# A two-layer transformer on one core: another order of the pieces within a slot

### Which function is being tuned?

```python
x = x + _L0_attn_ref(_layernorm(x), ...)   # low-rank q and kv with biases, rope over 128, 16 heads of 8, full softmax
x = x + _L0_ffn_ref(_layernorm(x), ...)    # 8 experts, top 2 of softmax scores + bias, and 2 shared experts
x = x + _L1_attn_ref(_layernorm(x), ...)   # ternary weights, rms norm of q and k, 4 kv heads, causal, rms norm of the output
x = x + _L1_ffn_ref(_layernorm(x), ...)    # 6 experts, top 2 of sigmoids, normalized, and 1 shared expert
# an expert: h = silu(xt @ w1.T) * (xt @ w3.T);  y = y + gate[:, None] * (h @ w2.T)
```

### Which lines change?

Only the table changes: which half-round each piece is issued in. What is computed, the buffers and the transfers stay. In layer 1 both turns of the head outputs go from half-round 4 to 0; in layer 0 the second goes from 4 to 0. The statistics of the next input go from 3 and 2 to 1. The gates are turned and sent in half-round 31 instead of 25 and 26, and the steps that choose them stand further apart. Experts begin in pairs early (half-round 1 in layer 1, 6 and 7 in layer 0), pause, and go on from 23 or 24; the last of layer 0 ends in 31 instead of 29. In layer 1 query and key are turned in 22 and split in 23, both in 18 before. The split of the weights, once in the program, goes from 12 to 3.

```diff
 PLAN = dict(
     weights=(
-        {12: "w_split", 20: "w_ternary", 24: "w_turn"},),
+        {3: "w_split", 20: "w_ternary", 26: "w_turn"},),
     prepare=(
-        {3: "a_stats", 5: "a_norm", 8: "a_turn", 9: "a_latent", 13: "a_rope_k a_key a_split_k a_value",
-         15: "a_rope_q", 17: "a_query", 21: "a_split_q", 24: "a_norms", 27: "a_peak", 28: "a_flag", 31: "a_shift"},
-        {2: "a_stats", 5: "a_norm", 7: "a_turn", 9: "a_qkv", 11: "a_square", 13: "a_rms", 15: "a_rope",
-         17: "a_gain", 18: "a_transpose a_split_k a_split_q", 31: "a_shift"}),
+        {1: "a_stats", 2: "a_norm", 7: "a_turn", 10: "a_latent a_rope_k", 12: "a_key", 14: "a_split_k",
+         15: "a_value", 16: "a_rope_q", 18: "a_query", 23: "a_split_q", 28: "a_norms", 30: "a_peak",
+         31: "a_flag a_shift"},
+        {1: "a_stats", 5: "a_norm", 7: "a_turn", 10: "a_qkv a_square", 13: "a_rms", 16: "a_rope",
+         20: "a_gain", 22: "a_transpose", 23: "a_split_k a_split_q", 31: "a_shift"}),
     gather=(
-        {0: "f_out01", 4: "f_out23", 5: "f_turn f_project", 6: "f_stats", 8: "f_norm", 10: "f_split",
-         12: "f_logits", 14: "f_scores", 18: "f_choose0", 20: "f_choose1", 23: "f_choose2", 25: "f_gates"},
-        {4: "f_out01 f_out23", 6: "f_turn f_rms", 8: "f_project", 9: "f_stats", 11: "f_norm", 12: "f_split",
-         15: "f_logits f_scores", 18: "f_choose0", 21: "f_choose1", 24: "f_choose2", 26: "f_gates"}),
+        {0: "f_out01 f_out23", 6: "f_turn f_project", 7: "f_stats", 8: "f_norm", 10: "f_split",
+         12: "f_logits", 17: "f_scores", 20: "f_choose0", 24: "f_choose1", 28: "f_choose2", 31: "f_gates"},
+        {0: "f_out01 f_out23", 7: "f_turn f_rms", 8: "f_project", 9: "f_stats", 12: "f_norm", 16: "f_split",
+         18: "f_logits", 20: "f_scores f_choose0", 25: "f_choose1", 29: "f_choose2", 31: "f_gates"}),
     experts=(
-        {1: "x", 4: "x", 7: "x x", 14: "x x", 19: "x", 22: "x", 25: "x", 27: "x", 29: "x_last"},
-        {1: "x", 5: "x", 11: "x", 13: "x", 17: "x", 19: "x", 25: "x", 26: "x_last"}))
+        {1: "x", 3: "x", 6: "x", 7: "x", 13: "x x", 23: "x", 25: "x", 27: "x", 29: "x", 31: "x_last"},
+        {1: "x x", 10: "x", 12: "x", 15: "x", 24: "x", 26: "x", 29: "x_last"}))
```

### What did one profiled run look like?

One profiled execution on the slowest core, in us unless ns is written; L12 is line 12 of the kernel. 1 busy time (PEld: TensorE's weight loads), 2 busy tenths in 40 slices (PEclk: granted clock), 3 DMA queues, 4 the chain that ended last, 5 costly groups with the idle time before them and its releaser, 6 DMA issues.

```text
span 1183.4 us, 18241 instructions
## 1 busy us (share of the span) xinstructions
PE 954.5 (81%) x6622; PEld 452.3 (38%) x6629; DVE 748.8 (63%) x2220; ACT 566.1 (48%) x817; POOL 161.8 (14%) x136
## 2 busy tenths in 40 slices
PE   3668888888888888888889879797887879698966
PEld 1112233434343343343344344343434444344434
DVE  3485476565775657758476574775848485766574
ACT  1457655546555565655544334444444535344411
POOL 1000011021110111201112011110101111111122
PEclk9699999999999999998899789988899999999989
DMA  5210301213022130210403104022030404021102
GB/s 200 63 44 29 125 19 53 100 32 122 1 63 91 31 122 1 81 73 15 140 1 108 46 1 135 1 71 65 28 109 1 135 1 134 3 76 51 63 1 72
DMA packets 51943, 74.23 MB, mean 63 GB/s; under 512 B 3313, under 2 KB 49201, under 8 KB 49393
## 3 DMA queue, kind: packets, MB, share of 16 engines
q1 hardware_dynamic: 51824, 72.75, 19.1%
HBM read 55.47 MB, written 17.27 MB: 61 GB/s over the span
## 4 chain that ended last, share of the span: by engine, by line
PE 46%; DVE 32%; issue 10%; ACT 8%; DMA 3%; DVEq 0%; SPq 0%; POOLq 0%; POOL 0%; ACTq 0%
PE ps L966 10%; PE ps L1094 7%; PE ps L948 5%; PE ps L1072 4%; ACT prob L430 4%; DVE work L806 3%; PE ps L1074 3%; PE ps L1073 3%; DVE work L812 3%; PE ps L982 3%; PE ps L952 2%; PE ps L1050 2%; ACT work L484 2%; DMA x_in<-out 2%; DVE a_xn L563 1%
## 5 line engine op out<-in xcount | busy, mean ns | idle before, releaser
L430 ACT ACTIVATE prob<-ps 128x1024 f32<-128x1024 f32 (+3 forms) x512 | 421.3, 861 | 253.0 <-PE ps L952 134.4
L966 PE MATMUL ps<-prob,vals 128*32 128x512 f32 (+3 forms) x2048 | 247.8, 557 | 25.6 <-DVEq L702 14.7
L948 PE MATMUL ps<-q_st,k_st 32*128 32x512 f16 (+3 forms) x1024 | 147.6, 357 | 27.9 <-ACT prob L430 20.9
L806 DVE SCALAR_TENSOR_TENSOR work<-work,ps 128x512 f32<-128x512 f32 x136 | 93.3, 686 | 104.8 <-ACT work L484 103.2
L1094 PEld LDWEIGHTS ps<-down,work 128*128 128x128 f32 x1088 | 146.4, 199 | 26.4 <-issue 10.5
L484 ACT ACTIVATE work<-ps 128x512 f32<-128x512 f32 x136 | 81.3, 598 | 151.9 <-PE ps L1074 151.4
L1094 PE MATMUL ps<-down,work 128*128 128x128 f32 x1088 | 149.0, 284 | 1.0 <-POOL work L405 1.0
L1072 PE MATMUL ps<-f_hi,up_hi 128*128 128x512 f16 x272 | 112.1, 412 | 33.5 <-DVE vals L588 8.6
L405 POOL TENSOR_TENSOR work<-work 128x512 f32<-128x512 f32 x56 | 72.5, 1295 | 474.8 <-DVE work L812 474.8
L405 POOL TENSOR_TENSOR work<-work,gate_cols 128x512 f32<-128x512 f32 x56 | 72.2, 1289 | 416.7 <-DVE work L812 416.7
L1074 PE MATMUL ps<-f_hi,up_lo 128*128 128x512 f16 x272 | 111.0, 408 | 0.0
(11 more groups left out here) (181 smaller groups left out, 985.6 us busy)
## 6 DMA issues: line engine op xcount, KB each, us to landing
k_st<-k_rows SPq DMA_DIRECT2D x16, 512.0 KB, 4.0
q_st<-q_rows SPq DMA_DIRECT2D x16, 512.0 KB, 3.9
work<-g_rows SPq DMA_DIRECT2D x4, 2048.0 KB, 7.7
gate_cols<-g_rows SPq DMA_DIRECT2D x4, 2048.0 KB, 7.5
work<-g_rows SPq DMA_DIRECT2D x4, 1536.0 KB, 7.0
gate_cols<-g_rows SPq DMA_DIRECT2D x4, 1536.0 KB, 7.5
k_rows<-khi SPq DMA_DIRECT2D x32, 128.0 KB, 2.4
q_rows<-qhi SPq DMA_DIRECT2D x32, 128.0 KB, 2.9
```

Of the source, the lines that this page charges most:

```text
L430: A(prob[:, j % 3, 2 * half:2 * half + 2, q0:SEQ], ps[:, 2 * half:2 * half + 2, q0:SEQ], ACT.Exp, scale=SCORE_SCALE[layer]).then_inc(sems[ ...
L806: V.scalar_tensor_tensor(u[:, k % 2, :], th[:, k % 2, :], 1.0, ps[:, AB, :], ALU.add, ALU.mult).then_inc(a_read, 1)
L948: last = mm(ps[:, hh, q0:SEQ], k_st[head, own, g, kb * P:(kb + 1) * P], q_st[head, own, g, q0:SEQ], start=True, stop=not layer)
L966: last = mm(ps[32 * hh:32 * hh + 32, OB, q0:SEQ], vh, prob[:, j % 3, hh, q0:SEQ], start=kb == 0, stop=kb == NT - 1)
```

### How fast was the old version?

| | |
|---|---|
| time, median of 3 runs | 1189.23 us (1178.77 to 1194.06) |
| profiled execution, its own time | 1185.42 us |
| its span | 1183.4 us |
| TensorE busy | 954.5 us, 81% of the span |
| VectorE busy | 748.8 us, 63% |
| ScalarE busy | 566.1 us, 48% |
| GpSimd busy | 161.8 us, 14% |
| mean granted TensorE clock | 0.936 |
| the chain that ended last | PE 46%, DVE 32%, issue 10%, ACT 8%, DMA 3% |

### Did it help?

Slower: a run takes 3.6% more time than it did.

The changed kernel takes 1228.47 us, the median of 4 runs (1227.43 to 1231.9), against 1185.24 us before (1178.77 to 1194.06). The ratio is 1.0365, 95% interval 1.0286 to 1.0443: slower by 3.7%.

What follows compares the result with a forecast made beforehand. The prediction took TensorE, busy 81% of the span, to bound the kernel. From 1189 us it added 53 us for the late input and took off 26 us for shorter waits: 1216 us, range 1168 to 1262.

Steps and rivals of the forecast that it cites:

- main chain of causes: Gates in half-round 31 make x_in late; VectorE waits at the statistics, and TensorE meets that wait at the second expert.
- price of the late input: TensorE's loss: about 3 us in each of 6 layer 0 slots, 5 us in each of 7 layer 1 slots, 53 us.
- three places named for what comes back: Layer 1's shift (4.11 us at a slot's end), waits on the expert's first product (22.9 us) and the norm (20.1 us).
- the next input arrives late: At slot ends, x_in leaves together with gate rows, broadcast and store, and lands some 9 us into the next slot.
- the statistics in half-round 1: VectorE waits there in order ahead of the first expert; TensorE's second expert needs the banks VectorE has not read.
- a fallen clock for layer 1 alone: In layer 1, about 5 us lost in each of 7 slots, partly after a clock that fell.
- What the change gives back: Shorter TensorE waits at the shift, the expert's first product and the norm: 2 us from each of 13 slots, 26 us.
- The wait at the shift: At a layer 1 slot's end, TensorE held 4.11 us while query load and broadcast shared queues; only part returns.

### Why was the prediction right, and where its steps missed?

The prediction said 1216 us with 1168 to 1262, slower at 0.51. Measured were 1228.47 us. The direction and the main chain of causes held. The price of the late input was put too low, one of the three places named for what comes back did not give anything, and one wait was put down to the wrong cause.

**The main cause: the next input arrives late and VectorE waits for it ahead of the first experts.** The gates are turned in the last half-round, so gate rows, broadcast, store and input leave together (369.14 to 372.98 us in one slot) and the input lands after 8.47 us, well into the next slot; the prediction said some 9 us. VectorE then waits 67.4 us in all, 17.8 before. With the input load alone issued earlier and the changed table kept, the kernel took 1156.93 us, 71.5 us less. The same earlier load in the old table is worth 1.2%, 1.7% or 20 us at the end of the interval, so some 51 of the 71.5 us or more are the price of the late input in the new order. Moving only the gates late in the old table made the input late too and cost 4.5%, 1237.24 us.

**Why a wait of VectorE became one of TensorE.** The prediction said that the statistics in half-round 1 stand ahead of the expert whose banks TensorE needs. This held: TensorE's wait at an expert's first weights is 73.2 us, 7.8 before. With the statistics put back to half-rounds 3 and 2, and the norm of layer 0 to 5, that wait was 20.5 us and the kernel took 1175.64 us, though the input landed no earlier (7.5 us behind its issue at the median, 7.6 in the changed kernel). So 52.8 of the 71.5 us hang on the place of these pieces.

**The size of that term was wrong.** The prediction took 3 us in each of 6 slots of layer 0 and 5 us in each of 7 slots behind them, 53 us. The kernel with the early input and the changed one can be compared by the times at which they store the results: the gap is 34.3 us at the sixth result, the last before the slots in which both layers are in work (602.48 - 568.22), and 74.1 us seven slots later (1117.26 - 1043.19), about 5.7 us in a slot of either kind. The miss is mostly in layer 0, and the step that failed there is when TensorE meets the wait. The prediction had it reach half-round 3, with the second expert, about 9 us into the slot, when the input lands. In the layer 0 slot whose input load leaves at 372.98 us it had finished all work ahead of that expert at 378.61, 5.6 us behind the load; the input landed 8.5 us behind it, and VectorE needed another 2.3 us for the statistics and the first bank. So TensorE stood for 5.14 us, not 3, and then worked at the lower clock:

```profile
372.50:384.00 11.50, 5.20 (x35) 2.61 (x36) 4.36 (x20) 4.18 (x5) 0.00 (x0) 0.94 0.68 228
384.00:392.00 8.00, 7.16 (x34) 2.44 (x33) 4.76 (x19) 4.05 (x5) 0.00 (x0) 0.66 0.00 1
```

These are two stretches of that slot in the changed kernel: length, busy time of PE, PEld, DVE, ACT and POOL, granted clock, share and rate of the transfers. The clock is 0.94 up to the end of the wait and 0.66 in the 8 us behind it, a mix of the levels of 2.4 and 1.2 GHz. The Trainium skill, TensorE: Matmul & The Clock Gate, section "What's actually happening", says that the throttled state is the default and activity releases it; the trace agrees, with 0.38 us for a matmul before the wait and 0.61 behind it. Over the whole program TensorE is busy for 987.7 us in the changed kernel (mean granted clock 0.898) and 955.9 us with the early input (0.930), for the same matmuls. Of the 73.2 us between their spans, 31.8 are longer matmuls and 41.4 idle time; the wait at an expert's first weights alone is 50.7 us longer (73.2 against 22.5), and other waits are shorter. The prediction named a fallen clock for layer 1 alone and gave it no number. A wait of an engine whose clock depends on its activity has to be priced with what follows it.

**What the change gives back came near, in part by luck.** The prediction took 2 us from each of 13 slots, 26 us. The kernel with the input in time is 28.3 us faster than the kernel before by the medians (1185.24 - 1156.93). Part of that can be the earlier load and not the order: against the old order with the same earlier load the new one is faster by 1.1% (13 us) by the ratios, 2.2% by the medians. The places were mostly others than those named. With the input in time TensorE's wait on the norm fell from 20.1 to 1.8 us and the one on the expert's first product from 22.9 to 16.8, 24.4 us together. But the wait at the shift, from which a part was to return, rose from 14.7 to 25.1 us, and the one at the experts' first weights from 7.8 to 22.5, which takes back 25.1. The gain that is left is the sum of many small waits: all waits of TensorE together went from 223.2 to 194.0 us. It comes unevenly: 5.8 us by the first stored result, 12.1 by the sixth, and 23.7 by the eighth, where the slot with layer 0's experts and layer 1's attention shrank from 80.7 to 70.5 us.

**The wait at the shift had another cause.** The shift is a branch at a slot's end, which TensorE passes only when VectorE has reached its side of it. The prediction said that the query load was slowed by the broadcast and held it. In the kernel before that load never took more than 4.2 us, and in the slot quoted, where it left at 792.97 us, it was due to land by 797.2, when the broadcast had only been issued (797.16). What is late is VectorE's side of the branch: it took 6.80 us there. With the gates, and the steps that choose them, put back early in the changed table, the wait for the input fell to 15.6 us, but the waits at the shift rose from 24.9 to 45.2 us and the kernel took 1192.61 us, level with before. In the slots looked at, 6.4 us passed from VectorE's last work to TensorE's release with the broadcast in flight and 2.8 us without it, and the two transfers of the instruction queues came at 862 to 864.6 us in the first, 3 to 5.5 us after VectorE was free, and within 1.7 us in the second. That points to code of the branch loaded behind the broadcast; this was inferred from the times and not isolated. So in the new table the late gates are good for the shift and bad for the input, and of the kernels tried the one with late gates and an early input load is the fastest.

**Why the rows can't be judged one by one.** The experts' new row alone in the old table took 1256.99 us, 6.5% slower than before, with no late input; TensorE then waited 51.0 us for the norm ahead of the router, 20.1 before. In the changed table, with the input in time, the same row is part of a kernel that is faster than before.

### What carries over to other kernels?

When a piece that ends in a transfer is moved to the end of a stage, look at what is issued behind it in the same queue, and at where the engine that awaits that later transfer stands in its own order. An in-order engine hands its wait to everyone whose buffers it has yet to free, so a load should be awaited behind the work that others need, or issued ahead of the large transfer; here the first was worth 52.8 us and the second 71.5 us, against a kernel that does neither. And a moved row of a joint schedule is tested with its neighbours: alone it may cost more than the whole change.

### What did the hardware show that was not expected?

- A branch on VectorE and TensorE released TensorE 2.8 us after VectorE's last work when no broadcast was in flight, and 6.4 us after it when a broadcast of 1536 KB was, with the transfers of the instruction queues later by about as much. The Trainium skill, DMA: Bandwidth & Descriptors, section "Issuing engines are not separate DMA queues", says that transfers started by ScalarE, SyncE or GpSimd all run on the same 16 engines and interleave. The trace agrees for the stretch from 862 to 863.5 us, where the kernel's own transfers took 81.3% of the 16 engines' time and one instruction transfer 4.3%.
- In the slot shown, a wait of 5.14 us on TensorE was followed by 8 us at a granted clock of 0.66. Summed over the program the late input brought 31.8 us of longer matmuls beside 41.4 us of idle time, three quarters as much again.
